# Moving one image's score matmuls behind another image's combine matmuls in TensorE's order

## The edit

In TensorE's list for a handover, `attn_scores(g, 1)` goes from before `comb_out(prev, 1, 0, True)` to behind `attn_xT(g, 2, prev)`. The lists of the other engines stay as they are, and so do all waits, tiles and banks.

```diff
                 attn_g(g, 1, True)
                 comb_fin(prev, 0, True)
                 attn_pT(g, 0, True)
-                attn_scores(g, 1)
                 comb_out(prev, 1, 0, True)
                 attn_xT(g, 2, prev)
+                attn_scores(g, 1)
                 attn_out(g, 0, True)
                 attn_v(g, 1)
                 comb_out(prev, 1, 1, True)
```

## What the kernel has to compute

```python
h = concat([cls_tok, edges(x)], axis=1)                  # 16 x 257 x 256
# attention, on layernorm(h)
scores = einsum('bsk,btk->bst', q, k) * SCALE
masked = where(tril(scores) == 0, -inf, scores)
h = h + einsum('bst,btv->bsv', softmax(masked, axis=-1), v)
# soft mixture of experts, on layernorm(h)
logits   = einsum('bnd,esd->bnes', xn, sn)
dispatch = softmax(logits, axis=1)
combine  = softmax(logits.reshape(b, n, e * s), axis=-1)
slots = einsum('bnd,bnes->besd', xn, dispatch)
eo    = gelu(slots @ w1 + b1) @ w2 + b2
h = h + einsum('bmd,bnm->bnd', eo.reshape(b, e * s, D), combine)
```

## Baseline

| | |
|---|---|
| median of three runs | 1393.66 us (1392.63 to 1394.6) |
| the profiled execution | 1392.63 us, span 1390.8 us |
| TensorE (PE) busy | 1313.7 us, 94% |
| VectorE (DVE) busy | 959.7 us, 69% |
| ScalarE (ACT) busy | 825.5 us, 59% |
| GpSimd (POOL) busy | 393.5 us, 28% |
| TensorE share of the chain that ended last | 74% |

### Profiler output for the unedited kernel

The page is one execution under the profiler, slowest core; times in us unless marked ns, Lnnn a source line. Parts: engine busy times, 40 slices in busy tenths (PEclk is TensorE's granted clock), DMA queues, the critical chain, the costliest instruction groups (busy, mean ns, idle before and its releaser), DMA issues.

```text
span 1390.8 us, 24499 instructions
## 1 busy us (share of the span) xinstructions
PE 1313.7 (94%) x8149; PEld 1131.4 (81%) x8149; DVE 959.7 (69%) x1873; ACT 825.5 (59%) x1653; POOL 393.5 (28%) x315
## 2 busy tenths in 40 slices
PE   5877999999989999999989999999999999999998
PEld 4766668888889678888889767888888867888898
DVE  6767767777866876778777676787786677443443
ACT  3145886555545786556555677565555588555552
POOL 0002125443301214435301113454410212444420
PEclk9989999999999999999999999999999999999999
DMA  4000024343200004434300004343300002333310
GB/s 160 24 1 1 1 66 137 116 132 113 73 9 16 9 31 129 132 113 133 97 1 16 16 1 131 116 129 108 125 26 16 17 0 64 105 97 101 95 39 31
DMA packets 90385, 94.81 MB, mean 68 GB/s; under 512 B 6804, under 2 KB 82120, under 8 KB 90312
## 3 DMA queue, kind: packets, MB, share of 16 engines
q1 hardware_dynamic: 90312, 93.90, 21.4%
HBM read 86.03 MB, written 4.21 MB: 65 GB/s over the span
## 4 chain that ended last, share of the span: by engine, by line
PE 74%; DVE 14%; issue 5%; ACT 4%; SPq 1%; POOL 1%; DMA 1%; DVEq 0%; ACTq 0%; POOLq 0%
PE ps L528 21%; PE ps L530 20%; PE ps L529 20%; PE ps L757 6%; PE ps L533 5%; DVE ps L1465 2%; PE ps L547 2%; DVE cT_lo L1418 2%; DVE dT L1754 1%; DVE fin L1816 1%; DVE hres L1670 1%; ACT prob L1107 1%; ACT dT L1169 1%; DVE sm L1642 1%; DVE mx L1644 1%
## 5 line engine op out<-in xcount | busy, mean ns | idle before, releaser
L528 PE MATMUL ps<-w_hi,hT_lo 128*128 128x256 f32 x1024 | 293.6, 287 | 6.7 <-DVE hT_lo L1418 3.3
L530 PE MATMUL ps<-w_hi,hT_hi 128*128 128x256 f32 x1024 | 289.6, 283 | 0.0
L529 PE MATMUL ps<-w_lo,hT_hi 128*128 128x256 f32 x1024 | 289.2, 282 | 0.0
L1198 ACT ACTIVATE ps<-ps,b1T 128x512 f32<-128x512 f32 x256 | 168.0, 656 | 115.4 <-PE ps L530 115.3
L481 POOL TENSOR_TENSOR w_lo<-w_in,w_hi 128x512 fp32r<-128x512 f32 x128 | 165.2, 1292 | 246.3 <-ACT w_hi L1011 246.3
L486 POOL TENSOR_TENSOR w_lo<-w_in,w_hi 128x512 fp32r<-128x512 f32 x128 | 166.0, 1297 | 239.7 <-DVE w_hi L1778 239.7
L1418 DVE TENSOR_TENSOR hT_lo<-ps,hT_hi 128x512 fp32r<-128x512 f32 x256 | 173.9, 687 | 77.5 <-ACT hT_hi L1011 68.6
L528 PEld LDWEIGHTS ps<-w_hi,hT_lo 128*128 128x128 f32 x1024 | 195.2, 191 | 31.0 <-DVE eo_f L1785 11.1
L528 PE MATMUL ps<-slot_hi,w_lo 128*128 (+3 forms) x536 | 209.8, 391 | 0.0
L530 PE MATMUL ps<-slot_hi,w_hi 128*128 (+3 forms) x536 | 207.1, 386 | 0.0
L529 PE MATMUL ps<-slot_lo,w_hi 128*128 (+3 forms) x536 | 206.1, 384 | 0.0
(11 more groups left out here) (276 smaller groups left out, 2634.6 us busy)
## 6 DMA issues: line engine op xcount, KB each, us to landing
w_in<-in_L_ffn_w_dram SPq DMA_DIRECT2D x256, 256.0 KB, 2.7
xrow<-in_x_dram SPq DMA_DIRECT2D x14, 768.0 KB, 4.9
b_b<-in_L_ffn_b_dram SPq DMA_DIRECT2D x32, 128.0 KB, 3.1
out_dram<-fin SPq DMA_DIRECT2D x16, 256.0 KB, 2.0
gray<-gray SPq DMA_DIRECT2D x28, 112.0 KB, 2.3
x_p<-in_x_dram SPq DMA_DIRECT2D x2, 768.0 KB, 4.7
sn_n<-n_L_ffn_slot_embeds_dram SPq DMA_DIRECT2D x1, 1024.0 KB, 9.3
gray<-gray SPq DMA_DIRECT2D x28, 15.0 KB, 2.1
```

Source lines behind the costliest of these rows:

```text
L528: nc.tensor.matmul(o, w_lo, x_hi, start=first, stop=False, skip_group_check=shared)
L529: nc.tensor.matmul(o, w_hi, x_lo, start=False, stop=False, skip_group_check=shared)
L530: return nc.tensor.matmul(o, w_hi, x_hi, start=False, stop=last, skip_group_check=shared)
L1198: nc.scalar.activation(bank(k), bank(k), ACT.Gelu, bias=b1T[:, bass.ds(e * J + j, 1)])\
```

## Forecast, written ahead of the run

TensorE was taken to bound the handover; three handovers at 1.5 us less 0.25 us handed back add 3.75 us to 1393.7 us, giving 1397.4 us, range 1395.2 to 1398.8 us.

## Timing with the edit

Run time went up by 0.59%.

The changed kernel took 1402.27 us, median of four runs (1401.91 to 1403.23), beside 1394.13 us for the kernel before: ratio 1.0059, 95% interval 1.0045 to 1.0074, so 8.1 us slower. A second comparison, on another occasion and with more runs of the kernel before, gave 1401.31 against 1394.84 us: ratio 1.0042 (1.0028 to 1.0056), 5.9 us slower. Both kernels spread: one set of 26 executions of the kernel before ran from 1391.71 to 1399.07 us with a median of 1396.48, and all nine of the changed kernel that belong to the first comparison from 1398.83 to 1404.67 us with a median of 1402.14, so four of each do not pin a median to a microsecond. The change makes the kernel slower; taken together the two intervals reach from 3.9 to 10.3 us, and the comparison with more executions gives some 6 us. 1397.4 us was forecast.

The account below looks back on a forecast made before the run.

Parts of the forecast that it names:

- The combine has a wait of its own: At each handover, the combine may not write its bank before VectorE finishes image 0's outputs; TensorE idles about 2.9 us.
- The score matmuls come on top: Behind the transposes of image 2, twelve score matmuls delay later TensorE work by 1.5 us a handover, 0.25 us handed back.
- The scores would still come in time for the mask: In the handover, scores would end near 1059.7, before the mask needs them at 1060.21, so VectorE and ScalarE are not delayed.
- The combine then runs "at the same time as before": After the longer idle time, TensorE would run the combine and the transposes of image 2 at unchanged times.
- The short later waits could take up the whole of it: Later handover and dispatch waits, set by VectorE and ScalarE, absorb nearly 1.5 us: 1394.6 us; chance within 0.2% 0.26.

## Looking back

### Why the prediction was wrong, and what of it was right

The main cause of the slowdown: at each of the three handovers the change makes TensorE stand idle for 2.95 us in one piece instead of 1.21 us, because the combine of image 1 must wait until VectorE has finished the outputs of image 0, and the scores no longer fill that wait. That has two parts. The scores come on top, 0.8 to 1.2 us a handover where the clock held because the idle time had been filled. And TensorE's granted clock falls from 1.00 to 0.50 behind the idle time, which stretches the combine from 2.97 to 4.34 us.

- *The combine has a wait of its own, for the outputs of image 0, and TensorE would idle for about 2.9 us instead of 1.2.* Right: 2.95 us, on the outputs (from 1051.72 us, where the transposes end, and not from 1051.5). When the kernel before, in its own order, was given just that wait, it took 1402.95 us, as long as the changed one (1402.27 and 1401.31 us). When VectorE finished those outputs ahead of the low part of g, the reciprocal sums and the low part of pT, the changed order ran with a wait of 1.49 us in 1393.59 us, against 1396.48 us for the kernel before.
- *The score matmuls come on top, 1.5 us, with 0.25 us handed back: 1.25 us a handover, 3.75 us in all.* Right in size, if a little too much. With the idle time filled by 24 needless matmuls the clock did not fall, and the three delays were 1.12, 0.84 and 1.15 us, 3.1 us together; with the wait in the old order and no fall a delay was 1.38 us. What was handed back did not come from where the prediction took it, the wait of 0.50 us of the transposes of image 2, which was 0.56 us afterwards; from where it did come is not shown.
- *The scores would still come in time for the mask, so VectorE and ScalarE are not delayed.* The first half held and the second did not. The mask waits for the low part of xT of image 2, whose transposes stand behind the stretched combine, so the slow clock delayed them: the mask of the third handover ran at 1065.19 us, 6.94 us behind the combine's start, where it was 5.54 us before. With the idle time filled and the clock at 1.00 it was 5.53 us.
- *The combine then runs "at the same time as before".* This is the step that failed. It starts in time but lasts 1.37 us longer, since the sum took the spacing of 0.12 us from a timeline at full clock and carried it behind an idle time more than twice as long. The missing term is 1.3 to 1.5 us for each fall; both traces of the changed kernel show it in all three handovers. Delays of 2.68, 2.35 and 2.65 us then make 7.7 us, twice the forecast of 3.75 us. The sum also started from 1393.7 us, the median of three executions of the kernel before, and the 37 later ones have a median of 1396.1 us.
- *The short later waits could take up the whole of it, 1394.6 us.* They did not; at 25 us behind the place the delay stands, and it is carried to the end.

Why not always 7.7 us: the kernel before loses such falls too. Behind the two waits at the start of each handover (1.1 and 1.8 us) its traces show five falls in six handovers, the traces of the changed kernel two in six. Each missing one gives back about 1.35 us. The changed kernel's second trace has one of them missing beside the first trace of the kernel before and is 6.3 us longer in span: 7.7 less 1.35. Its first trace has all three missing, which leaves 3.7 us, and still it is 6.2 us longer. The rest arose in the stages of the experts, where nothing was changed: ScalarE waited longer there for a row of the input to arrive, 4.8 and 4.4 us (until 209 and 861 us) against 2.8 and 2.7 us in the kernel before. These two places cost 3.6 us, and some 1 us was gained elsewhere, most of it before 150 us. The first of them lies ahead of the first changed instruction, at 406 us, and the changed kernel's second trace has 2.9 and 3.0 us there. For an average execution the mean clock, 0.9855 before and 0.9837 after, makes the additional falls worth 0.0018 x 1400 = 2.5 us, an estimate. With the 3.1 us for the scores that is 5.6 us, and 5.9 us was measured (3.9 to 7.8). The first comparison's 8.1 us (6.3 to 10.3) used four executions of the kernel before between 1392.6 and 1395.0 us, while 26 others had a median of 1396.48 us; both intervals hold 6.3 to 7.8 us.

What stays open: how much of the clock's part comes up in an average execution, since the mean clock also holds the slow stretches near the start of an execution, which differ between executions of one kernel. The filled kernel's interval against the kernel before, -0.3 to +4.3 us, does not pin it. Nor is it shown why fewer falls stood at the start of the handovers in the changed kernel; since they differ between two traces of one kernel, six handovers each decide little.

### What to carry to other kernels

When two pieces of work of an in-order engine change places, look for the piece that was hiding a wait of the other: here the scores took just the time until the combine was allowed to begin. Then ask how long TensorE stands still in one piece, because a wait can be charged twice, once as idle time and once as matmuls at half clock behind it; busy time does not show this, the spacing of the starts and the granted clock by stretch do. Where the order is wanted for another reason, bring the producer forward on its own engine, as moving the outputs ahead in VectorE's list did.

### What the runs showed of the hardware

I had not expected that so short an idle time would bring the clock down. Waits of 1.21 and 1.49 us in one piece, in otherwise full TensorE work, left it at 1.00 in all the handovers traced here. Behind 2.87 to 2.96 us it fell to 0.50 in seven of nine, and it did not in the other two, with the same kernel and the same wait. In all of them transposes stood right ahead of the wait, so no run here tells whether the same wait behind other matmuls does it too. A fall made 24 matmuls of 128x258 take 4.24 to 4.34 us instead of 2.97. The length of one wait does not decide it alone: the two waits of 1.1 and 1.8 us, some 7 us apart, at the start of each handover were followed by a fall in 12 of the 21 handovers traced.

An unchanged kernel spread from 1389 to 1399 us, the quicker executions at the higher mean clock: in one set of 26, those below 1393.1 us had 0.987 to 0.991 and those above 1395.9 us 0.983 to 0.987. The falls at the handovers, some 1.35 us each, are only a part of that. Of two traces of the kernel before, one had lost 3.8 us by 100 us, at a granted clock of 0.75 instead of 0.84 from 45 to 100 us. A change worth a few us is therefore better priced by the delay from just before the changed place to just behind it than by two spans.
